# Moving three PSUM copies from ScalarE to VectorE in an FFT-attention and ternary-FFN layer

## The chip, the cores and the metric

The kernel runs on the 8 cores of one Trainium2 chip. Each core takes one of the 8 sequences of the batch and runs the same program; the cores exchange no data. The metric is the device time in microseconds of the slowest core.

A core's engines are TensorE (PE in the profile; its weight loads are PEld), VectorE (DVE), ScalarE (ACT), GpSimd (POOL) and SyncE (SP). Each works through its own instructions in order. ScalarE, GpSimd and SyncE also issue transfers from their instruction streams (ACTq, POOLq and SPq rows).

## The reference

One sandwich layer on x of shape (8, 2048, 2048), that is batch, positions and features:

```python
x = x + layernorm(attn(layernorm(x), W_q, W_kv, W_o))
x = x + layernorm(ffn(layernorm(x), W_fc, W_proj))

def attn(x):                      # 16 heads of 128
    q, kv = heads(x @ W_q.T), heads(x @ W_kv.T)
    qf, kvf = unit(fft(q)), unit(fft(kv))      # unit: divided by its 2-norm over the head
    kvf = cumsum(kvf, axis=positions)
    return merge(ifft(qf * kvf).real) @ W_o.T

def ffn(x):                       # hidden size 8192
    h = square(relu(x @ ternary(W_fc).T))
    return rms_norm(h) @ ternary(W_proj).T
```

`ternary` rounds a weight to -1, 0 or 1 times the mean absolute value of its group of 64.

## The kernel before

Activations lie with features on the 128 partitions and positions along the row. A sequence is worked in four groups of T = 512 positions, and a group's 2048 features are 16 tiles of 128x512, one head each. Matmuls are in bf16 and add up in PSUM, whose eight banks hold one 128x512 tile each. An FFT over a head of 128 is a matmul with a 128x128 cosine or sine matrix.

There is no planner. Python code emits the instructions of all engines in one order through a small class `Em`. `em.op` and `em.dma` derive the waits from the keys of the buffers read and written, and each engine runs its own instructions in the order of emission. An instruction that waits therefore holds everything behind it on its engine, transfers included. `em.op` has one more rule for keys that name PSUM banks: if the last reader was another engine, the new reader waits for it, so two engines never read a bank at the same time. `em.fence()` makes all engines wait for everything emitted so far.

The stages, in order:

- **Query stage** (loop at L509, four groups). LayerNorm of x, then the projection `proj` with W_q (called at L537), the rsqrt of the head norms `head_rsqrt` (L543), and the normed q written to memory.
- **kv stage** (loop at L582, four groups). `proj` with W_kv (L591), `head_rsqrt`, a running sum over positions, then for each head the forward transforms, the complex product, and its two parts a and b written to memory (a_scr, b_scr).
- **Output stage** (loop at L683, four groups). First the inverse loop: for each of 16 tiles ScalarE issues the loads of a (L687) and b (L690) into one of two buffers, TensorE does two matmuls (L695, L696) into one of two banks, and the result is copied out of PSUM into `vh_bf` (L699). Then the output projection: for each of 16 output tiles 16 matmuls (L710) into one of two banks, Square out of PSUM (L716), a copy out of PSUM into `a_bf` (L719), and two matmuls with a column of ones that add up the copy and the square for the LayerNorm (L722, L726). Then LayerNorm rows (`ln_rows`, L294 to L310), three VectorE passes over the whole group (L736, L741, L746), which write `vh_bf` and `a_bf` again, and the store of `vh_bf` to x2_scr (L749). The next x is loaded behind it (L734).
- **FFN stage** (loop at L777, four groups). Matmuls with W_fc (L817) and W_proj (L863).

In `proj` each of 16 output tiles is 16 matmuls (L365) into one of two banks, Square out of PSUM (L371), a copy out of PSUM (L374), and later a matmul that adds up the square (L353). TensorE may write a bank again once Square and copy have read it.

The ternary weights are made beside the attention. `tern_tile` (L426) emits the work for one tile of 128x2048: a load by SyncE, Abs and Sign on ScalarE (L435, L438), six VectorE instructions (L441 to L465), a store by GpSimd (L469). 128 of these, and then 64 transposes of W_proj (L490, stored at L495), stand in a list. `drain(n)` emits the next n at fixed places: 6 ahead of `proj` in the query stage (L531), 6 behind it (L542), 6 at the group's end (L550); 8 at each of three places in the kv stage (L594, L611, L661), the last ahead of the next group's `proj`; 10 at three places in the output stage. The 128 weight tiles run out in the second group of the kv stage, the transposes in the first group of the output stage.

Of the kernel before, what the change touches and what calls it, by code (L numbers as in the profile page):

```python
# [176 lines left out]
def build_nc():  # L177
# [29 lines left out]
    em = Em()  # L207
    es = ExitStack()
    with es:
# [49 lines left out]
        def c2(tile, c):  # L259
            return tile[:, c * T:(c + 1) * T]  # L260
# [84 lines left out]
        def proj(wsb, wkeys, src, src_key, pbks, pbkeys, dst, dst_key,  # L345
                 hsq_bank, hsq_key, sqb, sqkeys):
            w3 = wsb.rearrange("p (k m) -> p k m", m=D)
            sq_hold = [None] * NK
            pend = []

            def flush_stat():
                m, i = pend.pop(0)
                em.op("tensor", lambda h, m=m, i=i: h.matmul(  # L353
                    hsq_bank, thsel[:, m * H:(m + 1) * H], sqb[i],
                    start=(m == 0), stop=(m == NK - 1)),
                    reads=(sqkeys[i], "chsel"), writes=(hsq_key,))

            nsq = len(sqkeys)
            for m in range(NK):
                i = m % nsq  # L360

                def mmf(h, m=m, i=i):
                    last = None
                    for k in range(NK):
                        last = h.matmul(  # L365
                            pbks[i % 2], w3[:, k, m * P:(m + 1) * P],
                            c2(src, k), start=(k == 0), stop=(k == NK - 1))
                    return last
                em.op("tensor", mmf, reads=(src_key,) + wkeys,
                      writes=(pbkeys[i % 2],))  # L370
                em.op("scalar", lambda h, i=i: h.activation(  # L371
                    sqb[i], pbks[i % 2], AF.Square),
                    reads=(pbkeys[i % 2],), writes=(sqkeys[i],))
                em.op("scalar", lambda h, m=m, i=i: h.copy(  # L374
                    c2(dst, m), pbks[i % 2]),
                    reads=(pbkeys[i % 2],), writes=(dst_key,))
                pend.append((m, i))
                if len(pend) > min(2, nsq - 2) if nsq > 2 else len(pend) > 0:
                    flush_stat()
            while pend:  # L380
                flush_stat()
# [200 lines left out]
        for g in range(NG if PHASES >= 3 else 0):  # L582
# [29 lines left out]
            for c in range(NK):  # L612
                i = c % 2
# [69 lines left out]
        for g in range(NG if PHASES >= 4 else 0):  # L683
            gsl = slice(g * T, (g + 1) * T)
            for c in range(NK):
                i = c % 2
                em.dma("scalar", lambda h, c=c, i=i, gsl=gsl: h.dma_start(  # L687
                    out=abA[i][:, :], in_=a_scr[c * P:(c + 1) * P, gsl]),
                    reads=(f"as{g}_{c}",), writes=(f"abA{i}",))
                em.dma("scalar", lambda h, c=c, i=i, gsl=gsl: h.dma_start(  # L690
                    out=abB[i][:, :], in_=b_scr[c * P:(c + 1) * P, gsl]),
                    reads=(f"bs{g}_{c}",), writes=(f"abB{i}",))

                def invf(h, i=i):
                    h.matmul(bk(VP0 + i), tCi, abA[i][:, :], start=True, stop=False)  # L695
                    return h.matmul(bk(VP0 + i), tSi, abB[i][:, :], start=False, stop=True)  # L696
                em.op("tensor", invf,
                      reads=(f"abA{i}", f"abB{i}", "cdft"), writes=(f"vp{i}",))
                em.op("scalar", lambda h, c=c, i=i: h.copy(  # L699
                    c2(vh_bf, c), bk(VP0 + i)),  # L700
                    reads=(f"vp{i}",), writes=("vh_bf",))
            drain(10)
            w3o = wo_sb.rearrange("p (k m) -> p k m", m=D)
            for m in range(NK):
                i = m % 2

                def mmo(h, m=m, i=i):
                    last = None
                    for k in range(NK):
                        last = h.matmul(  # L710
                            bk(PA0 + i), w3o[:, k, m * P:(m + 1) * P],
                            c2(vh_bf, k), start=(k == 0), stop=(k == NK - 1))
                    return last
                em.op("tensor", mmo, reads=("vh_bf",) + WOK,
                      writes=(f"pa{i}",))
                em.op("scalar", lambda h, i=i: h.activation(  # L716
                    sq3_t[i][:, :], bk(PA0 + i), AF.Square),
                    reads=(f"pa{i}",), writes=(f"sq3{i}",))
                em.op("scalar", lambda h, m=m, i=i: h.copy(  # L719
                    c2(a_bf, m), bk(PA0 + i)),  # L720
                    reads=(f"pa{i}",), writes=("a_bf",))
                em.op("tensor", lambda h, m=m: h.matmul(  # L722
                    bkrow(SSUM), tones[:, :], c2(a_bf, m),
                    start=(m == 0), stop=(m == NK - 1)),
                    reads=("a_bf", "cones"), writes=("ssum",))
                em.op("tensor", lambda h, m=m, i=i: h.matmul(  # L726
                    bkrow(SSQ), tones[:, :], sq3_t[i][:, :],
                    start=(m == 0), stop=(m == NK - 1)),
                    reads=(f"sq3{i}", "cones"), writes=("ssq",))
            drain(10)  # L730
            ln_rows("ln2", bkrow(SSUM), bkrow(SSQ), ("ssum", "ssq"),
                    D, 2, gsl)
            bc_mm2(bc23, "bc23", bk(6), bk(7), "pbc6", "pbc7", None)
            em.dma("gpsimd", lambda h, g=g: h.dma_start(  # L734
                out=r3(x_bf3), in_=xsl(xT, g)), writes=("x_bf3",))
            em.op("vector", lambda h: h.tensor_tensor(  # L736
                r3(vh_bf), r3(a_bf),
                bc23[:, 0:T].unsqueeze(1).broadcast_to([P, NK, T]),
                op=ALU.mult),
                reads=("a_bf", "bc23"), writes=("vh_bf",))  # L740
            em.op("vector", lambda h: h.tensor_tensor(  # L741
                r3(a_bf), r3(vh_bf),
                bc23[:, T:2 * T].unsqueeze(1).broadcast_to([P, NK, T]),
                op=ALU.subtract),
                reads=("vh_bf", "bc23"), writes=("a_bf",))
            em.op("vector", lambda h: h.tensor_tensor(  # L746
                vh_bf[:, :], a_bf[:, :], x_bf3[:, :], op=ALU.add),
                reads=("a_bf", "x_bf3"), writes=("vh_bf",))
            em.dma("gpsimd", lambda h, g=g: h.dma_start(  # L749
                out=xsl(x2_scr, g), in_=r3(vh_bf)),  # L750
                reads=("vh_bf",), writes=(f"x2s{g}",))
            drain(10)
# [24 lines left out]
        for s in range(NG if PHASES >= 5 else 0):  # L777
# [20 lines left out]
            for oct_ in range(8):  # L798
# [9 lines left out]
                for m8 in range(8):  # L808
                    m = oct_ * 8 + m8
# [147 lines left out]
```

How the kernel before makes its waits and increments, by code:

```python
        def run(h, sems, wl=wl, fn=fn, eng=eng):  # L99
            for (k, n), v in wl.items():
                h.wait_ge(sems[(k, n)], v)
            fn(h).then_inc(sems[("e", eng)], 1)
# [18 lines left out]
        def run(h, sems, wl=wl, fn=fn, q=q, s=s):  # L121
            for (k, n), v in wl.items():
                h.wait_ge(sems[(k, n)], v)
            fn(h).then_inc(sems[("d", (q, s))], 16)
# [21 lines left out]
            def run(h, sems, wl=wl):  # L146
                for (k, n), v in wl.items():
                    h.wait_ge(sems[(k, n)], v)
```

## Time and profile before

| | us |
|---|---|
| median of the 2 timed runs | 6146.08 |
| lowest and highest of them | 5937.7, 6354.46 |
| profiled execution, its own time | 5916.78 |
| its span, slowest core (core 1) | 5915.1 |
| spans of the other cores | 5882.5 to 5910.4 |
| TensorE busy in the span | 3027.6 (51%) |
| VectorE busy | 2001.6 (34%) |
| ScalarE busy | 1084.9 (18%) |
| GpSimd busy | 239.0 (4%) |

The span runs from the first to the last instruction of a core; the execution's own time has 1.7 us around it. Times in rows are microseconds from the span's start, durations in the grouped rows are in nanoseconds where said. "Idle before" is the time an engine stood still ahead of an instruction, and the name behind the arrow is what ended it. In this execution the query stage runs from about 144 to 1290 us, the kv stage to 2719, the output stage to 3538 and the FFN stage to the end.

### The profile page before, as it was taken

How to read it: one execution, taken by the hardware profiler on the slowest of the kernel's cores; microseconds unless marked ns; L12 is line 12 of the kernel's file. 1: busy time of each engine (PE TensorE's matmuls, PEld its weight loads, DVE VectorE, ACT ScalarE, POOL GpSimd, SP SyncE). 2: the span in 40 equal slices, each digit the busy share in tenths (PEclk: the TensorE clock that was granted, in tenths of full speed). 3: DMA queues.
4: the chain of work that ended last, by engine and by line, in shares of the span. 5: the costliest groups of instructions: out<-in, count | busy, mean ns of one | idle time of the engine just before them, and what ended most of it. 6: DMA issues, size and time to landing. Idle time of an engine off the chain costs nothing.

```text
span 5915.1 us, 41773 instructions; the slowest of 8 cores (5882.5 to 5915.1 us)
## 1 busy us (share of the span) xinstructions
PE 3027.6 (51%) x12580; PEld 1191.7 (20%) x12580; DVE 2001.6 (34%) x2373; ACT 1084.9 (18%) x1337; POOL 239.0 (4%) x420
## 2 busy tenths in 40 slices
PE   0505040404032133420543458995899589958995
PEld 0101010101011011100111113342334233423342
DVE  5464655643784944050101112202220222022202
ACT  2323233312233221110111111100110011001100
POOL 0000000000010101010000000000000000000000
PEclk9857575757556565755876789997999799979997
DMA  7353535362443345456422217543754385438542
GB/s 179 93 160 106 153 107 147 122 155 82 129 141 114 103 133 121 130 127 153 96 54 57 50 40 138 105 144 112 139 104 143 114 139 103 143 108 143 103 144 98
DMA packets 895773, 699.41 MB, mean 118 GB/s; under 512 B 694466, under 2 KB 768578, under 8 KB 879170
## 3 DMA queue, kind: packets, MB, share of 16 engines
q1 hardware_dynamic: 746178, 386.17, 28.0%
q0 software_dynamic: 68096, 201.35, 11.3%
q10 hardware_dynamic: 81280, 109.21, 7.4%
q8 instruction: 107, 1.75, 0.1%
q14 instruction: 112, 0.92, 0.1%
HBM read 411.24 MB, written 159.51 MB: 96 GB/s over the span
## 4 chain that ended last, share of the span: by engine, by line
PE 46%; DMA 22%; DVE 14%; issue 9%; another core or an unknown queue 4%; ACT 3%; SPq 2%; ACTq 1%; DVEq 0%; POOLq 0%; POOL 0%
PE pall L817 16%; PE pall L863 15%; PE pall L365 5%; DMA arena<-pj_t 4%; PE pall L710 4%; DMA arena<-b_scr 4%; DVE arena L459 3%; DVE arena L441 3%; DMA pjT_t<-arena 3%; SPq L802 2%; DMA fc_t<-arena 2%; DMA arena<-rq_scr 2%; DMA pj_t<-arena 2%; DMA arena<-qn_scr 1%
## 5 line engine op out<-in xcount | busy, mean ns | idle before, releaser
L817 PE MATMUL pall<-arena 128*128 128x512 bf16 x4096 | 935.7, 382 | 44.0 <-DMA arena<-fc_t 44.0
L863 PE MATMUL pall<-arena 128*128 128x512 bf16 x4096 | 900.9, 383 | 30.5 <-DVE arena L871 26.6
L365 PE MATMUL pall<-arena 128*128 128x512 bf16 x2048 | 489.8, 395 | 602.9 <-DMA arena<-x_scr 217.1
L280 PE MATMUL pall<-arena,tones 128*1 128x512 bf16 x192 | 87.7, 465 | 861.0 <-DMA arena<-xT 636.5
L863 PEld LDWEIGHTS pall<-arena 128*128 128x128 bf16 x4096 | 403.7, 99 | 526.9 <-issue 54.7
L817 PEld LDWEIGHTS pall<-arena 128*128 128x128 bf16 x4096 | 382.5, 98 | 532.9 <-issue 113.2
L441 DVE TENSOR_REDUCE arena<-arena 128x32 f32<-128x2048 bf16 x128 | 292.0, 2281 | 485.5 <-ACT arena L435 485.4
L435 ACT ACTIVATE arena<-arena 128x2048 bf16<-128x2048 f32 x128 | 244.3, 1909 | 866.1 <-DMA pj_t<-arena 411.9
L365 PEld LDWEIGHTS pall<-arena 128*128 128x128 bf16 x2048 | 196.7, 101 | 868.9 <-issue 671.6
L294 DVE TENSOR_SCALAR rows<-pall 1x512 f32<-1x512 f32 x16 | 10.9, 679 | 1043.8 <-PE pall L726 794.7
L827 DVE TENSOR_TENSOR arena<-arena 128x512 bf16<-128x512 bf16 x256 | 108.7, 425 | 743.7 <-ACT arena L824 743.7
L871 DVE TENSOR_TENSOR arena<-pall,rows 128x512 bf16<-128x512 f32 x64 | 44.3, 692 | 909.7 <-PE pall L863 903.6
L284 ACT ACTIVATE arena<-arena 128x512 bf16<-128x512 bf16 x192 | 111.7, 623 | 1290.7 <-DVE arena L871 959.6
L617 PE MATMUL pall<-arena,tdft 128*128 128x512 bf16 x64 | 37.6, 587 | 577.0 <-DMA arena<-qn_scr 577.0
L824 ACT ACTIVATE arena<-pall 128x512 bf16<-128x512 f32 x256 | 152.8, 597 | 894.6 <-PE pall L817 869.8
L453 DVE TENSOR_TENSOR arena<-arena 128x2048 bf16<-128x2048 bf16 x128 | 293.4, 2292 | 13.6 <-DVE arena L450 0.3
L459 DVE TENSOR_TENSOR arena<-arena 128x2048 bf16<-128x2048 bf16 x128 | 292.4, 2285 | 0.0
L695 PE MATMUL pall<-arena,tdft 128*128 128x512 bf16 x64 | 37.5, 586 | 414.1 <-DMA arena<-b_scr 414.1
L438 ACT ACTIVATE arena<-arena 128x2048 bf16<-128x2048 f32 x128 | 242.5, 1895 | 0.0
L710 PE MATMUL pall<-arena 128*128 128x512 bf16 x1024 | 240.0, 389 | 3.9 <-ACT arena L699 3.9
L280 PEld LDWEIGHTS pall<-arena,tones 128*1 128x1 bf16 x192 | 17.9, 94 | 882.0 <-issue 877.8
L371 ACT ACTIVATE arena<-pall 128x512 bf16<-128x512 f32 x128 | 76.4, 597 | 586.6 <-PE pall L365 580.5
(93 smaller groups left out, 2213.7 us busy)
## 6 DMA issues: line engine op xcount, KB each, us to landing
arena<-wfc SPq DMA_DIRECT2D x64, 1024.0 KB, 5.6
arena<-wproj SPq DMA_DIRECT2D x64, 1024.0 KB, 5.9
arena<-pjT_t SPq DMA_DIRECT2D x256, 256.0 KB, 2.6
arena<-pjT_t ACTq DMA_DIRECT2D x256, 256.0 KB, 2.7
fc_t<-arena POOLq DMA_DIRECT2D x64, 512.0 KB, 3.6
pj_t<-arena POOLq DMA_DIRECT2D x64, 512.0 KB, 4.2
pjT_t<-arena POOLq DMA_DIRECT2D x64, 512.0 KB, 3.0
arena<-xT POOLq DMA_DIRECT2D x8, 2048.0 KB, 17.5
```

The lines of the kernel that those rows point to most:

```text
L284: em.op("scalar", lambda h, k=k, i=i: h.activation(sq_bufs[i], c2(src_tile, k), AF.Square), reads=(src_key,), writes=(sq_keys[i],))
L365: last = h.matmul(pbks[i % 2], w3[:, k, m * P:(m + 1) * P], c2(src, k), start=(k == 0), stop=(k == NK - 1))
L435: em.op("scalar", lambda h: h.activation(p_ab[j][:, :], p_w[j][:, :], AF.Abs), reads=(kw,), writes=(kab,))
L438: em.op("scalar", lambda h: h.activation(p_sgn[j][:, :], p_w[j][:, :], AF.Sign), reads=(kw,), writes=(ksg,))
L441: em.op("vector", lambda h: h.tensor_reduce(p_gs[j][:, :], p_ab[j].rearrange("p (g e) -> p g e", e=64), axis=AX.X, op=ALU.add), reads=(kab ...
L453: em.op("vector", lambda h: h.tensor_tensor(p_msk[j].rearrange("p (g e) -> p g e", e=64), p_ab[j].rearrange("p (g e) -> p g e", e=64), p_T ...
L459: em.op("vector", lambda h: h.tensor_tensor(p_ss[j].rearrange("p (g e) -> p g e", e=64), p_sgn[j].rearrange("p (g e) -> p g e", e=64), p_s ...
L710: last = h.matmul(bk(PA0 + i), w3o[:, k, m * P:(m + 1) * P], c2(vh_bf, k), start=(k == 0), stop=(k == NK - 1))
L802: lambda h, pi=pi, k=k, oct_=oct_: h.dma_start(out=pieces[pi][:, k * 1024:(k + 1) * 1024], in_=fc_t[oct_ * 1024:(oct_ + 1) * 1024, k * P:( ...
L817: last = h.matmul(bk(bi), pieces[pi][:, k * 1024 + m8 * P:k * 1024 + (m8 + 1) * P], c2(x3_bf, k), start=(k == 0), stop=(k == NK - 1))
L824: em.op("scalar", lambda h, bi=bi, er=er: h.activation(rt_t[er][:, :], bk(bi), AF.Relu), reads=(f"pb{bi}",), writes=(f"rt{er}",))
L863: last = h.matmul(bk(j8), stripe[si][:, j8 * P:(j8 + 1) * P], c2(h2, m), start=(m == 0), stop=(m == NMH - 1))
```

## The change

Three copies out of PSUM are emitted for VectorE (`tensor_copy`) instead of ScalarE (`copy`): the copy of `proj`, which serves the query and the kv stage (128 instructions), the copy of the inverse loop (64) and the copy of the output projection (64). What they read and write, their place in the order of emission and their keys stay the same. Square stays on ScalarE.

```diff
@@ -371,7 +371,7 @@
                 em.op("scalar", lambda h, i=i: h.activation(
                     sqb[i], pbks[i % 2], AF.Square),
                     reads=(pbkeys[i % 2],), writes=(sqkeys[i],))
-                em.op("scalar", lambda h, m=m, i=i: h.copy(
+                em.op("vector", lambda h, m=m, i=i: h.tensor_copy(
                     c2(dst, m), pbks[i % 2]),
                     reads=(pbkeys[i % 2],), writes=(dst_key,))
                 pend.append((m, i))
@@ -696,7 +696,7 @@
                     return h.matmul(bk(VP0 + i), tSi, abB[i][:, :], start=False, stop=True)
                 em.op("tensor", invf,
                       reads=(f"abA{i}", f"abB{i}", "cdft"), writes=(f"vp{i}",))
-                em.op("scalar", lambda h, c=c, i=i: h.copy(
+                em.op("vector", lambda h, c=c, i=i: h.tensor_copy(
                     c2(vh_bf, c), bk(VP0 + i)),
                     reads=(f"vp{i}",), writes=("vh_bf",))
             drain(10)
@@ -716,7 +716,7 @@
                 em.op("scalar", lambda h, i=i: h.activation(
                     sq3_t[i][:, :], bk(PA0 + i), AF.Square),
                     reads=(f"pa{i}",), writes=(f"sq3{i}",))
-                em.op("scalar", lambda h, m=m, i=i: h.copy(
+                em.op("vector", lambda h, m=m, i=i: h.tensor_copy(
                     c2(a_bf, m), bk(PA0 + i)),
                     reads=(f"pa{i}",), writes=("a_bf",))
                 em.op("tensor", lambda h, m=m: h.matmul(
```

## Rows read from the trace of the kernel before

**Rows 1.** The page's chain that ended last: shares of the span by line.

```profile
PE pall L817 16%; PE pall L863 15%; PE pall L365 5%; DMA arena<-pj_t 4%; PE pall L710 4%; DMA arena<-b_scr 4%; DVE arena L459 3%; DVE arena L441 3%; DMA pjT_t<-arena 3%; SPq L802 2%; DMA fc_t<-arena 2%; DMA arena<-rq_scr 2%; DMA pj_t<-arena 2%; DMA arena<-qn_scr 1%
```

**Rows 2.** Waits of PE, 2719 to 3538: total us, times, longest.

```profile
PE pall L695 <- DMA arena<-b_scr: 414.1, 64, 80.1
```

**Rows 3.** Timeline, output stage, group 1: start, us, instruction [idle before <-releaser].

```profile
2964.75 0.59 ACT L699 CAST arena<-pall 128x512 bf16<-128x512 f32 x1 [26.24 <-DMA x_scr<-arena]
2965.24 0.51 ACTq L690 DMA_DIRECT2D arena<-b_scr  x1
2972.08 0.58 PE L695 MATMUL pall<-arena,tdft 128*128 128x512 bf16 x1 [29.84 <-DMA arena<-b_scr]
...
3031.99 0.59 ACT L699 CAST arena<-pall 128x512 bf16<-128x512 f32 x1 [3.72 <-PE pall L696]
3032.47 0.40 ACTq L690 DMA_DIRECT2D arena<-b_scr  x1
3035.09 0.59 PE L695 MATMUL pall<-arena,tdft 128*128 128x512 bf16 x1 [3.25 <-DMA arena<-b_scr]
3036.25 0.59 ACT L699 CAST arena<-pall 128x512 bf16<-128x512 f32 x1 [3.67 <-PE pall L696]
3036.98 5.40 PE L710 MATMUL pall<-arena 128*128 128x512 bf16 x16 [0.88 <-ACT arena L699]
```

**Rows 4.** Windows: stretch, busy us of PE..POOL, PE clock, DMA share, GB/s.

```profile
2985.00:3035.00 50.00, 11.13 (x22) 1.50 (x22) 0.00 (x0) 6.45 (x11) 0.00 (x0) 0.50 0.21 63
2720.00:2770.00 50.00, 3.64 (x8) 0.55 (x8) 0.00 (x0) 1.76 (x3) 2.49 (x4) 0.50 1.04 197
2770.00:2845.00 75.00, 13.33 (x27) 1.93 (x27) 0.00 (x0) 7.62 (x13) 3.75 (x7) 0.50 0.66 156
```

**Rows 5.** Timeline, output stage, group 0: tile 3, and the projection's start.

```profile
2769.40 0.58 PE L695 MATMUL pall<-arena,tdft 128*128 128x512 bf16 x1 [11.32 <-DMA arena<-b_scr]
...
2844.23 2.29 PE L710 MATMUL pall<-arena 128*128 128x512 bf16 x5 [1.30 <-ACT arena L699]
```

**Rows 6.** Groups by shape: busy us, mean ns of one, idle before.

```profile
L374 ACT CAST arena<-pall 128x512 bf16<-128x512 f32 x128 | 74.2, 580 | 0.0
L633 DVE CAST arena<-pall 128x512 bf16<-128x512 f32 x64 | 44.2, 691 | 16.0 <-PE pall L623 15.1
```

**Rows 7.** Timeline, output projection: a longer wait, and one whole tile.

```profile
2857.50 0.38 PE L722 MATMUL pall<-arena,tones 128*1 128x512 bf16 x1 [1.61 <-ACT arena L719]
...
3044.22 3.63 PE L710 MATMUL pall<-arena 128*128 128x512 bf16 x16
3047.94 0.60 ACT L716 ACTIVATE arena<-pall 128x512 bf16<-128x512 f32 x1 [4.39 <-PE pall L710]
3048.43 0.58 ACT L719 CAST arena<-pall 128x512 bf16<-128x512 f32 x1
3049.16 0.38 PE L722 MATMUL pall<-arena,tones 128*1 128x512 bf16 x1 [1.31 <-ACT arena L719]
```

**Rows 8.** Timeline: a VectorE instruction behind one of ScalarE.

```profile
3129.54 0.63 ACT L307 ACTIVATE rows<-rows 1x512 bf16<-1x512 f32 x1
3130.27 0.68 DVE L310 TENSOR_TENSOR rows<-rows 1x512 bf16<-1x512 f32 x1 [1.64 <-ACT rows L307]
```

**Rows 9.** Timeline, query stage: first copy and last L465, groups 0 and 3.

```profile
232.41 0.58 ACT L374 CAST arena<-pall 128x512 bf16<-128x512 f32 x1
239.75 1.23 DVE L465 TENSOR_TENSOR arena<-arena 128x2048 bf16<-128x2048 bf16 x1
...
1083.08 0.57 ACT L374 CAST arena<-pall 128x512 bf16<-128x512 f32 x1
1090.82 1.23 DVE L465 TENSOR_TENSOR arena<-arena 128x2048 bf16<-128x2048 bf16 x1
```

**Rows 10.** Timeline, kv stage, group 1.

```profile
1757.65 1.23 DVE L465 TENSOR_TENSOR arena<-arena 128x2048 bf16<-128x2048 bf16 x1
...
1762.27 3.63 PE L365 MATMUL pall<-arena 128*128 128x512 bf16 x16
```

## The prediction

> **What bounds the kernel now.** I read the chain that ended last first, because it shows in one line whether a single engine sets the end. None does [rows 1]: the two large FFN matmuls (L817, L863) hold about a third, and the rest is spread over TensorE, transfers and VectorE work. The attention stages pass from one engine to the next, so what is worth something there must be read stage by stage. The change touches three of these stages and leaves the FFN stage alone.
>
> In the output stage TensorE's largest wait is the second load of the inverse transform, b_scr, 414 us in 64 waits [rows 2]. The timeline of one such loop shows why [rows 3]. ScalarE copies tile c out of PSUM at 3031.99, and only behind that copy does its queue issue b_scr for c+1, at 3032.47. TensorE starts on it at 3035.09, and the next copy follows at 3036.25. One turn is 4.26 us, of which the load takes 2.62. There are two buffers for a and b, but the copy stands in ScalarE's order between the issue for c and the issue for c+1, so the second buffer is never filled early. The DMA engines are not the limit there: their share is 0.21 [rows 4].
>
> **The inverse loop, groups 1 to 3.** With L699 on VectorE, the issues on ScalarE's queue wait only for the matmuls of c-2, which free the buffer. Nothing else stands in that queue until the loop is over. Two loads of a and two of b are then under way. One buffer still takes its 4.26 us (matmuls, issue, landing), but two buffers are in this turn, so a tile costs half. At the turn of a group the copy of tile 0 must wait for the x2 store, which reads the same buffer (26.24 us of ScalarE's idle time, 2964.75 [rows 3]). On VectorE it waits just as long, but tiles 0 to 3 are loaded by then. From there to the output projection it now takes 3036.98 - 2964.75 = 72.2 us.
>
> The new stretch: copies 0 and 1, then the matmuls of tiles 2 and 3, let the loads of 4 and 5 be issued about 2.4 us after the store. Their landing is slowed by the next x load, as now (2965.24 to 2972.08 is 6.8 us [rows 3]), so tile 4 starts near 9. Pair 6 and 7 comes 5 later, still partly slowed; four more pairs at 4.4 bring tile 14 to 31.5. Tile 15, its copy and the hop make 34. The gain is 38 a group less 1 for denser traffic, 37, and 111 for three groups. Bounds: 42 a group if the x load does not slow anything (126), and 26 if loads of different tiles do not overlap and each costs 3.0 us, 0.40 for the issue of a and 2.62 from the issue of b to its matmul: 9 + 12 x 3.0 + 1 = 46 (79 for three groups).
>
> **Group 0** runs beside the load of W_o and the transposes of W_proj. Up to tile 3 the engines are full (share 1.04 [rows 4]), TensorE waits 11.32 us for b_scr and a tile takes about 12.5. Behind it, twelve tiles take (2844.23 - 2769.40) / 12 = 6.2 us each [rows 5] at a share of 0.66 [rows 4]. With full engines I take only the bubble between two loads, 1 us a tile, 4 in all; in the second stretch I take 3.5 us a tile, 32. Together 36. Bounds: 7 if the loads get no more than their present rate anywhere, 61 if both stretches halve.
>
> The Trainium skill (DMA: Bandwidth & Descriptors, Queues, rings and completion order) states that each DMA engine goes round-robin between the queues that have work, and takes one queue's descriptors in ring order. By that rule a deeper queue gains no share where the engines are full; the trace's wait of 11.32 us for a small load beside W_o agrees with it. Counted that way the first stretch gives the 4 us that I took, without it 25.
>
> **The output projection.** A 128x512 copy out of PSUM costs 691 ns on VectorE (L633) against 580 on ScalarE (L374) [rows 6]. The larger loss is overlap. Square at 3047.94 and copy at 3048.43 overlap on ScalarE by 0.11 us, and the sum matmul waits for the copy until 3049.16 [rows 7]. The kernel's own rule for PSUM makes readers of one bank on two engines wait for each other, so the VectorE copy starts after Square has ended: 3047.94 + 0.60, plus 0.10 for a hop from ScalarE to VectorE (3129.54 + 0.63 to 3130.27 [rows 8]), plus 0.69, plus 0.12 to the matmul as now, is 3049.45. That is 0.30 us a tile, and TensorE waits in order behind it: 64 tiles lose 19 us, taken as 20. Bounds 16 and 35 for a hop of 0.05 or 0.35.
>
> **The query stage.** Ahead of each projection six tiles of ternary weight work are queued on ScalarE and VectorE. VectorE ends its last tile after ScalarE. Now the first copy goes at 232.41, where ScalarE is through. Moved, it stands behind VectorE's last L465, which starts at 239.75 and lets the next instruction go 1.15 later: 8.5 us late. TensorE has only two banks and stands still after two tiles until that copy, as it does now. The four groups give 8.5, 11.3, 10.9 and 8.9 (first and last in [rows 9]), 40 with the longer copy. Behind the projection stand ternary work, the rsqrt of the head norms and the next group, all in order, so I count it in full. Bounds 30 and 45, for a small part regained by transfers. Within the loop the copies are free: a tile of matmuls takes 3.6 us and VectorE is idle.
>
> **The kv stage** uses the same helper. Its group 1 starts late, on the load of x1; VectorE's last tile of ternary work starts L465 at 1757.65, so copy 0 is done by about 1757.65 + 1.15 + 0.69 = 1759.5, before TensorE needs its bank again at 1762.27 [rows 10]. Groups 2 and 3 start later still behind transposes, group 0 behind the load of W_kv. Nothing is lost, with 2.8 us to spare in group 1; without that cover it would be a few us, once. In the six groups with ternary work behind the projection ScalarE no longer has the last copy, which starts 0.49 us after Square [rows 7], and turns to that work so much sooner: 3 us gained.
>
> **The sum.** 111 + 36 - 20 - 40 + 3 = 90 us. The span of 5915.1 becomes 5825 and the profiled execution's 5916.8 about 5827. Its bounds added up: 79 + 7 - 35 - 45 + 2 = 8, and 126 + 61 - 16 - 30 + 3 = 144. The lower of the two timed runs shown, 5937.7, stands 21 us above the profiled one; the median of the two, 6146.08, averages it with one 7% longer that no row here explains. My number is for executions like the first: between 5827 and 5848, 5838.
>
> **Rivals.**
> Loads don't overlap: the queue serves one tile at a time in every stretch. Then 79 + 7 + 3 - 20 - 40 = 29 us are gained: 5888. For it speaks the full-engine stretch; against it the share of 0.21 in the later groups [rows 4], and that a and b already fly together there.
>
> The tails hide: if the query stage's late copies are caught up by the transfers behind them, the 40 falls away: a gain of 130, 5787. Against it: behind each projection the work is in order on the same two engines.
>
> TensorE's clock falls in the output projection: this is the way to a slower kernel. Its idle time before the sum matmul grows from 1.31 to 1.61 us a tile. The granted clock is 0.50, the lower level of 1.2 GHz, in the inverse loop with its long waits [rows 4]; in the projection a tile's 16 matmuls take 3.63 us at the upper level [rows 7]. If the wider gap brought them to the lower one, they would take twice that: 64 x 3.6 = 232 us, and 5916.8 - 90 + 232 = 6059, 2.4% slower. It decides only if nearly all tiles lose; from 90 us, 25 tiles, the gain is gone. Against it: one tile with an idle time of 1.61 us before it, at 2857.50, is followed by matmuls at full speed [rows 7]. The Trainium skill (TensorE: Matmul & The Clock Gate, HAM oscillation) describes such a loss from waits inside a matmul loop; the gap at 2857.50 does not show it.
>
> **How the numbers follow.** About 2% is what a measurement of this kernel can tell from no change, here 118 us. The forecast case (gain 60 to 118) has 0.62; loads without overlap, or a mix that gains 0 to 60, 0.16; hidden tails or a group 0 that halves, over 118, 0.15; the clock 0.05 and other losses 0.02. So faster 0.15, same 0.78, slower 0.07. The range takes in both bounds of the sum and the 21 us between profile and run: 5775 to 5915.
>
> **What would show it.** In the profile after: tiles of the inverse loop 2.1 to 2.5 us apart, b_scr issues ahead of the copy, TensorE's wait for b_scr down from 414 us to between 200 and 270; the sum matmul's wait 1.6 instead of 1.3 us; the query stage's first copies right behind L465, TensorE's four waits there 9 to 11 us longer; FFN and kv stages as long as before. The prediction is wrong if b_scr's landing doubles as the second pair flies, or if the clock falls in the output projection.

## The result, and the profile after

The kernel after is 1.2% faster: the ratio to the kernel before is 0.9884, with a 95% interval of 0.9834 to 0.9933, some 69 us (40 to 99). Within 2%, as forecast, but 90 us had been forecast, and the median of the 11 timed runs, 5990.28 us, lies outside the range of 5775 to 5915. In some executions of either kernel some cores are granted less clock, which lifts the medians of all runs (6210.04 for the kernel before in the same series); the ratio compares the others, five of 5853.96 to 5893.32 us after with three of 5937.7 to 5962.04 before.

The windows of the profile after show one such core, core 0, and behind it a core at the full clock, core 2, both in the query stage's first projection (columns as in [rows 4]; the third number from the end is the granted clock).

```profile
250.00:300.00 50.00, 50.00 (x184) 18.42 (x182) 6.92 (x10) 5.97 (x10) 0.00 (x0) 0.81 0.02 9
```

```profile
250.00:290.00 40.00, 39.36 (x173) 16.26 (x177) 7.61 (x11) 6.38 (x11) 0.00 (x0) 1.00 0.07 25
```

Cores 0, 1, 6 and 7 have 0.81 there, cores 2 to 5 have it in the FFN stage; in the projection blocks between, the granted clock is 0.93 or more on every core. Each stage below is therefore read from cores at the full clock: medians of all eight cores before, and after of cores 2 to 5 in the query stage, of all eight in the kv and output stages, and of cores 0, 1, 6 and 7 in the FFN stage. A `proj` block is the time from the start of its first matmul to the start of its last.

| us | before | after | change | predicted |
|---|---|---|---|---|
| query stage, `proj` block of a group (first to last L365) | 98.6 | 109 | +10.5, four times: +42 | +40 |
| kv stage, `proj` block of group 1 | 77.1 | 85.0 | +8 | 0 |
| kv stage, the other three blocks | 77.1 | 78.6 | +1.5 each: +4 | -3 in all |
| output stage, group 0, issue of W_o to first L710 | 123.1 | 87.2 | -36 | -36 |
| inverse loop, groups 1 to 3, issue of the x2 store to first L710 | 83.0 | 48.2 | -34.8 each: -104 | -111 |
| output projection, a group (first L710 to end of last L726) | 89.8 | 96.5 | +6.7 each: +27 | +20 |
| FFN stage | 2371 | 2373 | +2, not counted | 0 |
| sum | | | -59 | -90 |

The sum of the stages, 59 us, lies inside the interval of 40 to 99 that the ratio gives.

The total of the query stage also holds transfers that vary: outside the blocks it took 855 to 900 us on the eight cores of the one execution before. So the blocks are compared, not the stage totals.

**The inverse loop.** TensorE's waits in the output stage of core 0, answering [rows 2]: waiter, releaser, total us, times, longest.

```profile
PE pall L695 <- DMA arena<-b_scr: 200.9, 47, 73.6
PE pall L722 <- DVE arena L719: 112.0, 64, 2.1
PE pall L695 <- DVE arena L699: 75.4, 10, 23.5
```

The wait for b_scr is halved: 414.1 in core 1 before [rows 2], 422.4 in core 0. What is left of the stall at the turn of a group is now booked on the copy on VectorE (75.4 us in 10 waits, 23.5 the longest): it is the wait for the x2 store, told one instruction later. The timeline of group 1 shows the new turn, to be held against [rows 3]:

```profile
3029.12 0.58 PE L695 MATMUL pall<-arena,tdft 128*128 128x512 bf16 x1 [1.14 <-DMA arena<-b_scr]
3029.50 0.63 PE L696 MATMUL pall<-arena,tdft 128*128 128x512 bf16 x1
3030.22 0.33 ACTq L687 DMA_DIRECT2D arena<-a_scr  x1
3030.31 0.69 DVE L699 CAST arena<-pall 128x512 bf16<-128x512 f32 x1 [1.46 <-PE pall L696]
3030.63 0.40 ACTq L690 DMA_DIRECT2D arena<-b_scr  x1
3031.33 0.59 PE L695 MATMUL pall<-arena,tdft 128*128 128x512 bf16 x1 [1.20 <-DMA arena<-b_scr]
```

The issues at 3030.22 and 3030.63 stand right behind the matmuls, beside the copy and no longer behind it, and TensorE already has the next tile 0.70 us after the second issue: that is a load issued a turn earlier. A tile takes 2.2 us where it took 4.26.

**The output projection**, one tile, against the tile in [rows 7]:

```profile
3060.86 3.63 PE L710 MATMUL pall<-arena 128*128 128x512 bf16 x16
3064.69 0.60 ACT L716 ACTIVATE arena<-pall 128x512 bf16<-128x512 f32 x1 [5.30 <-PE pall L710]
3065.39 0.69 DVE L719 CAST arena<-pall 128x512 bf16<-128x512 f32 x1 [5.20 <-ACT arena L716]
3066.22 0.38 PE L722 MATMUL pall<-arena,tones 128*1 128x512 bf16 x1 [1.74 <-DVE arena L719]
```

From Square to the copy 0.70 us instead of 0.49, from there to the sum matmul 0.83 instead of 0.73: 0.31 us, as worked out. But Square itself starts 0.20 us after the block of matmuls ends (3060.86 + 3.63 = 3064.49), where it started 0.09 after it: another 0.11. The tile takes 5.89 us where it took 5.47.

**The query stage**, group 0 of core 2, against [rows 9]:

```profile
242.22 1.23 DVE L465 TENSOR_TENSOR arena<-arena 128x2048 bf16<-128x2048 bf16 x1
243.37 0.68 DVE L374 CAST arena<-pall 128x512 bf16<-128x512 f32 x1
244.17 0.14 PEld L365 LDWEIGHTS pall<-arena 128*128 128x128 bf16 x2 [43.78 <-issue]
244.20 5.46 PE L365 MATMUL pall<-arena 128*128 128x512 bf16 x16 [43.31 <-DVE arena L374]
```

The first copy stands directly behind the last instruction of the ternary weight work, 1.15 us after its start, and TensorE waits 43.31 us, until that copy is done. All four such waits are 178.3 us in this core; before they were 136.0, behind ScalarE's copy. The difference of 42 us is what the four blocks lost.

**The kv stage**, group 1 of core 2, against [rows 10]:

```profile
1811.13 3.63 PE L365 MATMUL pall<-arena 128*128 128x512 bf16 x16
...
1819.91 1.23 DVE L465 TENSOR_TENSOR arena<-arena 128x2048 bf16<-128x2048 bf16 x1
1821.05 0.68 DVE L374 CAST arena<-pall 128x512 bf16<-128x512 f32 x1
...
1821.88 5.10 PE L365 MATMUL pall<-arena 128*128 128x512 bf16 x15 [5.91 <-DVE arena L374]
```

The second tile's matmuls run at 1811.13; the third tile's must wait 5.91 us for the copy of the first, and then run for a while at a granted clock of 0.50, the lower level (1821.9 to 1824.8; 1.00 after it). The 15 matmuls that the profile has of it take 5.10 us, where 16 take 3.63: some 1.7 us more.

### The profile page after: what moved, and what is told of

Read it like the earlier page. It is cut to its first block, busy times and chain, and to the rows that moved or that the text cites. A ratio compares the mean times of both kernels' runs of the same rounds, so it can differ in the third digit from the quotient of the medians.

```text
span 5962.6 us, 42455 instructions; the slowest of 8 cores (5874.8 to 5962.6 us)
## 1 busy us (share of the span) xinstructions
PE 3096.3 (52%) x12337; PEld 1217.2 (20%) x12580; DVE 2179.0 (37%) x2629; ACT 956.3 (16%) x1081; POOL 239.0 (4%) x420
## 4 chain that ended last, share of the span: by engine, by line
PE 48%; DMA 17%; DVE 16%; issue 9%; another core or an unknown queue 4%; ACT 3%; SPq 2%; ACTq 0%; DVEq 0%; POOLq 0%; POOL 0%
PE pall L863 16%; PE pall L817 16%; PE pall L365 7%; PE pall L710 4%; DVE arena L459 3%; DVE arena L441 3%; DMA arena<-b_scr 2%; SPq L802 2%; DMA fc_t<-arena 2%; DMA arena<-qn_scr 2%; DMA arena<-rq_scr 2%; DMA arena<-rkv_scr 2%; DVE arena L604 1%; PE pall L793 1%
## 5 line engine op out<-in xcount | busy, mean ns | idle before, releaser
L863 PE MATMUL pall<-arena 128*128 128x512 bf16 x4016 | 967.7, 405 | 36.1 <-DVE arena L871 27.0
L817 PE MATMUL pall<-arena 128*128 128x512 bf16 x4008 | 935.3, 388 | 58.6 <-DMA arena<-fc_t 45.4
L365 PE MATMUL pall<-arena 128*128 128x512 bf16 x2004 | 483.0, 394 | 657.4 <-DMA arena<-x_scr 214.7
L863 PEld LDWEIGHTS pall<-arena 128*128 128x128 bf16 x4096 | 420.5, 103 | 582.6 <-issue 289.7
L817 PEld LDWEIGHTS pall<-arena 128*128 128x128 bf16 x4096 | 386.6, 99 | 547.2 <-issue 172.8
L365 PEld LDWEIGHTS pall<-arena 128*128 128x128 bf16 x2048 | 196.6, 101 | 917.9 <-issue 720.4
L617 PE MATMUL pall<-arena,tdft 128*128 128x512 bf16 x64 | 37.6, 587 | 577.9 <-DMA arena<-qn_scr 577.9
L374 DVE CAST arena<-pall 128x512 bf16<-128x512 f32 x128 | 88.5, 691 | 612.4 <-ACT arena L371 611.6
L710 PE MATMUL pall<-arena 128*128 128x512 bf16 x1001 | 241.9, 394 | 6.1 <-DVE arena L699 4.5
```

The lines of the kernel that those rows point to most:

```text
L365: last = h.matmul(pbks[i % 2], w3[:, k, m * P:(m + 1) * P], c2(src, k), start=(k == 0), stop=(k == NK - 1))
L710: last = h.matmul(bk(PA0 + i), w3o[:, k, m * P:(m + 1) * P], c2(vh_bf, k), start=(k == 0), stop=(k == NK - 1))
L817: last = h.matmul(bk(bi), pieces[pi][:, k * 1024 + m8 * P:k * 1024 + (m8 + 1) * P], c2(x3_bf, k), start=(k == 0), stop=(k == NK - 1))
L863: last = h.matmul(bk(j8), stripe[si][:, j8 * P:(j8 + 1) * P], c2(h2, m), start=(m == 0), stop=(m == NMH - 1))
```

## The experiments

**One move alone: e1 and e2.** e1 is the kernel before with the inverse loop's copy alone moved, e2 the kernel after with that one moved back.

```diff
-                em.op("scalar", lambda h, c=c, i=i: h.copy(
+                em.op("vector", lambda h, c=c, i=i: h.tensor_copy(
                     c2(vh_bf, c), bk(VP0 + i)),
```

> The kernel before with the copy of the inverse loop alone (L699) on VectorE; the copies of the projections (L374, L719) stay on ScalarE. Theory: the change's gain sits wholly in the inverse loop and its losses in the two other moved copies. Then the inverse loops are as short as in the kernel after (groups 1 to 3 from 82.8 to about 48 us each, group 0 from 123 to about 87), a tile of the output projection keeps its 5.47 us, query and kv stages keep their 1283 and 1421 us, and the whole is about 140 us faster than before: a ratio of about 0.976. Rival: the inverse loop's gain is partly bought by the other moves (ScalarE free of the projection's copies), or is given back later in the stage: then the ratio lies near that of the kernel after, 0.988, or above it.

> The kernel after with the copy of the inverse loop (L699) back on ScalarE: only L374 and L719 are moved. Theory: the losses are additive and all come from these two lines: query stage +44 us against before, kv stage +12, output projection +6.7 us for each of four groups (27), inverse loops as before (82.8 us in groups 1 to 3): about 83 us slower than before, 1.4%. Rival: part of the loss of the query and kv stages comes from the faster inverse loop or from the execution itself; then these stages are not longer here than before, or by much less.

e1: ratio 0.9857, interval 0.9729 to 0.9985, and 5808.95 us in the profiled execution, 108 less than before. The output stage is 684.6 us against 828.2 (-144), with inverse loops of 48.2 to 48.5 and 86.6 us, an output projection of 5.467 us a tile, and `proj` blocks of 98.6 to 99.5 and 76.7 to 77.3 us (here and below medians of the eight cores, by group, unless said). The stage gains what the theory said; of the whole, 36 us less is seen. The core that ended last in e1, core 6, spent 907 us of the query stage outside the blocks, where it spent 855 before; the median of the eight spans fell by 132 us. The interval alone does not settle that e1 beats the kernel after; the stages do.

e2: 6001.75 us, 85 above the profiled execution before, with 83 expected. The blocks of the query stage are 109.2 to 109.7 us, those of the kv stage 78.3 to 78.6 and 86.0 in group 1, the output tile 5.894, the inverse loops as before (83.3 to 83.8, group 0 125.3). The losses come from L374 and L719 alone and add up with the gain.

**Where the query stage's loss sits: e3.**

```diff
-                em.op("vector", lambda h, m=m, i=i: h.tensor_copy(
+                em.op("scalar" if m < 2 else "vector", lambda h, m=m, i=i: (
+                    h.copy if m < 2 else h.tensor_copy)(
                     c2(dst, m), pbks[i % 2]),
```

> The kernel after, but the first two copies (m = 0, 1) of each call of proj run on ScalarE again, all later ones on VectorE. Theory: the loss of the query stage is the place of the first copy in VectorE's order, behind the last tile of the ternary weight work, and nothing else; with two copies on ScalarE TensorE's two banks are freed as before. Then the query stage is back from about 1329 to about 1283 us, the proj block of a group from 109 to 98.5 us, and the kv stage's group 1 from 85 to 77 us, while the rest of the kv stage's loss, 0.11 us a tile, stays. Rival: the loss is the dearer VectorE copy and the wait between the two engines in every tile; then the blocks stay at 109 and 85 us.

On the cores at full clock (0, 1, 6, 7) a block of the query stage takes 98.9 to 102.7 us, median 100, and on the same cores group 1 of the kv stage 78.4 (median) against 85.0, the other groups 78.0 to 78.7. Group 0 of core 0, timeline (lines behind L374 are one higher here), and TensorE's waits in the stage:

```profile
230.06 0.58 ACT L374 CAST arena<-pall 128x512 bf16<-128x512 f32 x1
230.38 1.23 DVE L466 TENSOR_TENSOR arena<-arena 128x2048 bf16<-128x2048 bf16 x1
230.52 0.61 ACT L371 ACTIVATE arena<-pall 128x512 bf16<-128x512 f32 x1
230.78 5.53 PE L365 MATMUL pall<-arena 128*128 128x512 bf16 x16 [32.89 <-ACT arena L374]
```

```profile
PE pall L365 <- ACT arena L374: 136.7, 4, 34.8
```

TensorE is let go at 230.78 while VectorE has a whole weight tile still ahead of it. The four waits are back at 136.7 (135.6 in this core before). So some 36 of the 42 us, and 6.6 of the 8 in group 1 of the kv stage, are the place of the first copies in VectorE's order, not what a copy costs there; about 1.4 us a block remain.

**The 0.11 us ahead of Square: e4 and e10.** In the kernel after, ScalarE's Square waits for three things: the matmul, VectorE's copy of two tiles before from the same bank, and its own Square of two tiles before, which writes the same buffer. In the kernel before it waits for the matmul alone; there, the copy between two Squares on ScalarE carried the wait on its own engine. The profile lists as many semaphores for them: one before, three after. e4 takes the wait for VectorE's old copy out of the kernel after. TensorE has written the bank again since that copy, and waited for it, so Square needs no wait of its own for it. `fresh` holds the banks that were read since they were written; "..." stands for lines left out, here and in the edits below.

```diff
+        self.fresh = set()
...
-                if lr and lr[1] != eng:
+                if lr and lr[1] != eng and r in self.fresh:
...
+                self.fresh.add(r)
...
+            self.fresh.discard(w)
```

> The kernel after, without the ScalarE Square's wait for VectorE's copy of the tile two before it from the same PSUM bank. The wait asks for something that TensorE has already waited for, since it wrote the bank again in between; the wait of the VectorE copy for the Square of its own tile stays. Theory: a tile of the output projection lost 0.32 us by the lost overlap and the slower copy, and 0.11 more by this second wait, which comes with its own cost though it is always met. Then the time from the last matmul of a tile to Square falls from 0.58 to 0.485 us, a tile from 5.89 to 5.78 us (7 us in four groups), and a tile of the kv projection from 4.88 to 4.77 (about 7 us in all groups). Rival: the 0.11 us are contention of the two engines at PSUM; then the tile stays at 5.89.

e10 goes the other way: the kernel before, with a wait put on Square. Each tile of `a_bf` gets a name of its own, in place of one for the whole buffer. No copy then waits for the copy before it, and Square must itself wait for its own engine's Square of two tiles before.

```diff
-                    reads=(f"pa{i}",), writes=("a_bf",))
+                    reads=(f"pa{i}",), writes=(f"abf{m}",))
...
```

> The kernel before, with one name for each tile of a_bf in place of one name for the whole buffer; engines, order and work are as before. It has one effect on the waits of the output projection: Square (L716) must wait, besides the matmul of its tile, for its own engine's Square of two tiles before, long done, since no copy before it carries that wait any more. Theory: each further wait of an instruction costs 0.055 us though it is met. In the kernel after, Square has two more waits than before (VectorE's copy and its own engine) and starts 0.11 later; with one of them gone it started 0.055 later. Then Square starts here 0.53 us after the last matmul's start instead of 0.476, and a tile takes 5.52 instead of 5.467 us (3.5 us in four groups). Rival: the lag comes from the copies on VectorE and its reads of PSUM; then nothing changes here and a tile stays at 5.467.

One tile of each, first e4 (its lines are three higher), then e10 (one higher):

```profile
3056.45 3.63 PE L713 MATMUL pall<-arena 128*128 128x512 bf16 x16
3060.23 0.60 ACT L719 ACTIVATE arena<-pall 128x512 bf16<-128x512 f32 x1 [5.24 <-PE pall L713]
```

```profile
3053.96 3.63 PE L711 MATMUL pall<-arena 128*128 128x512 bf16 x15
3057.74 0.60 ACT L717 ACTIVATE arena<-pall 128x512 bf16<-128x512 f32 x1 [4.45 <-PE pall L711]
3058.23 0.58 ACT L720 CAST arena<-pall 128x512 bf16<-128x512 f32 x1
3058.95 0.38 PE L723 MATMUL pall<-arena,tones 128*1 128x512 bf16 x1 [1.37 <-ACT arena L720]
```

Square waits for two semaphores in both, and starts 0.15 us after the block's end (3060.23 - 3060.08, 3057.74 - 3057.59), between the 0.09 of one wait and the 0.20 of three. A tile takes 5.838 us in e4 where it took 5.894, and 5.520 in e10, whose copies never left ScalarE, where it took 5.467 (medians). e4's expectation was half wrong: it named one wait for 0.11 us and won back 0.056. Each further wait, though long met, costs 0.055 us, and the two make the 0.11; nothing is left for the rival, contention at PSUM. The blocks of the kv stage without cover show the same: 77.5 us in e4 (groups 0, 2 and 3 together) against 78.6 after.

**Is it the second buffer? e5 and e6.** e1 with one, and with four, buffers each for a and b. The edit is that of e5; e6 has `NAB = 4`.

```diff
-        abA = [ar.bf16(T) for _ in range(2)]
-        abB = [ar.bf16(T) for _ in range(2)]
+        NAB = 1
+        abA = [ar.bf16(T) for _ in range(NAB)]
+        abB = [ar.bf16(T) for _ in range(NAB)]
...
```

> The kernel with only the inverse loop's copy on VectorE (e1), with one buffer for a and one for b instead of two. Theory: the gain of the inverse loop is the second buffer, which the copy's place in ScalarE's queue had kept empty; neither the copy's engine nor its duration is worth anything. Then with one buffer a tile is back at about 4.26 us (a turn of matmuls, issue and landing), the loops of groups 1 to 3 at about 80 us each against 48, and the output stage near 790 to 830 us. Rival: part of the gain is the free ScalarE queue or the copy itself; then the loop stays well below 70 us even with one buffer.

> The kernel e1 (only the inverse loop's copy on VectorE), with four buffers each for a and b. Theory: the loop is bound by the latency of a load, as many tiles as there are buffers in one turn of some 4.3 us. Then four buffers bring a tile of groups 1 to 3 from 2.1 to about 1.1 us or to what bounds next (two issues on ScalarE's queue, 0.82 us a tile, or TensorE at its lower clock), and a loop from 48 to about 35 us: some 40 us in three groups. Rival: the queue delivers a tile's 256 KB at a rate of its own, about one tile in 2.1 us whatever is queued; then the tile stays at 2.0 to 2.2 us and only the start of a loop gains, 2 to 4 us each.

Two turns of e5 in group 1:

```profile
2967.81 0.33 ACTq L689 DMA_DIRECT2D arena<-a_scr  x1
2967.90 0.69 DVE L701 CAST arena<-pall 128x512 bf16<-128x512 f32 x1 [3.51 <-PE pall L698]
2968.22 0.40 ACTq L692 DMA_DIRECT2D arena<-b_scr  x1
2971.09 0.58 PE L697 MATMUL pall<-arena,tdft 128*128 128x512 bf16 x1 [3.36 <-DMA arena<-b_scr]
```

With one buffer the issue is as early after the matmuls as in e1, the copy as far off the queue, and yet a tile takes 4.2 to 4.4 us again. The loops of groups 1 to 3 take 74.0 to 75.1 us and group 0 121.6. In groups 1 to 3 that is 8 less than before, two tiles' worth: the first loads no longer stand behind the copy that waits for the x2 store. All the rest of the gain, some 27 us a loop, is the second buffer. In e6 (one execution) the loops take 33.7 to 35.1 us, group 0 74.0, and the output stage 637 us; the last tiles come about 1.0 us apart, those beside the x load still 2.3. So with two buffers the time from a load's issue to its use bounds the loop, and a queue that gave one tile in 2.1 us is refuted.

**The waits in order that remain: e7, e8 and e9.** e7 is e1 with the sum matmuls of the output projection one tile later, and with those of the kv stage's `proj` (L353, the sums of the square) one tile later as well; e8 has four buffers too.

```diff
-                if len(pend) > min(2, nsq - 2) if nsq > 2 else len(pend) > 0:
+                if len(pend) > max(1, min(2, nsq - 2)):
...
+                if m:
+                    sums(m - 1)
+            sums(NK - 1)
...
```

The first pair is in `proj`; `sums(m)` holds the two matmuls that were L722 and L726.

> The kernel e1 with the sum matmuls of the output projection issued one tile later (those of tile m behind the matmuls of tile m + 1), and the square sums of the kv projection one tile later as well. Theory: in both loops TensorE stands still in its order for Square and copy of the tile just computed (1.3 us in the output projection, 0.8 in the kv projection), and with one tile in between that work lies beside 3.6 us of matmuls. Then a tile of the output projection goes from 5.47 to about 4.0 us (90 to 100 us in all), one of the kv projection from 4.77 to about 3.9 (45 to 58 us), and the whole is 230 to 300 us faster than before: a ratio of 0.95 to 0.96. Rival: the wait moves to the free bank, since only two banks take turns, or the denser matmuls are granted less clock: then a tile stays above 5 us and the whole is within 2% of e1.

> Kernel e7 with four buffers each for a and b. Theory: the gains add: e7's and the 40 us that four buffers give in the inverse loop (or 6 to 12 if the queue's rate bounds it). A ratio to the kernel before of 0.94 to 0.96. Rival: denser loads take the DMA engines from the load of W_o in group 0 or from the x loads, and it is no faster than e7.

e8, one tile of the output projection (L710 and L714 are its sum matmuls, L724 the 16 of a tile):

```profile
3052.32 3.63 PE L724 MATMUL pall<-arena 128*128 128x512 bf16 x16
3055.88 0.38 PE L710 MATMUL pall<-arena,tones 128*1 128x512 bf16 x1
3056.09 0.38 PE L714 MATMUL pall<-arena,tones 128*1 128x512 bf16 x1
3056.40 3.63 PE L724 MATMUL pall<-arena 128*128 128x512 bf16 x16
```

TensorE no longer stands still: 4.082 us a tile in both, 68 us a group against 89.8, 87 us in all. Blocks of the kv stage fall from 77.1 to 63.2 us, 56 in all, but the stage only from 1421 to 1391 in e7 and 1394 in e8. The output stage of e7 is 614.0 us against e1's 684.6; its runs give no ratio. e8 took 5651.82 us in its profiled execution, where the fastest run of the kernel before beside it took 5930.23: about 0.95, without an interval.

The gain given back showed in group 0. From the last sum matmul to the store of x2, e8 takes 54 us where it was 20.5 before (e7: 38):

```profile
2859.81 0.53 POOL L495 DMA_DIRECT2D pjT_t<-arena  x1 [7.53 <-DMA arena<-pj_t]
2860.34 1.17 POOL L743 DMA_DIRECT2D arena<-xT  x1
2875.50 4.42 DVE L755 TENSOR_TENSOR arena<-arena 128x8192 bf16<-128x8192 bf16 x1 [28.77 <-DMA arena<-xT]
```

The load of x stands on GpSimd's queue behind the stores of the transposed W_proj, each of which waits for its transpose. e9 takes only these stores off that queue:

```diff
-                    em.dma("gpsimd", lambda h: h.dma_start(
+                    em.dma("sync", lambda h: h.dma_start(
                         out=pjT_t[m * P:(m + 1) * P, :], in_=pt_buf[0][:, :]),
```

> Kernel e8 (late sums, four buffers) with the stores of the transposed W_proj (L495) on SyncE's queue instead of GpSimd's; the transposes that they wait for are on SyncE's queue already. Theory: with a faster group 0 the output stage runs into a new wait: the load of x for the residual stands on GpSimd's queue behind four such stores, each waiting about 8 us for its transpose, and the time from the last sum matmul of group 0 to the store of x2 grew from 20.5 us before to 54 in e8. With the stores off that queue it goes back to about 21 to 26 us, the output stage from 576 to about 545, and the whole is about 30 us faster than e8. Rival: the transposes and the load of x share the same DMA engines, so the load lands late anyway, or the transposes' end moves into the start of the FFN stage: then the 54 us shrink by less than 10, or the FFN stage or the tail before it grows by as much.

Group 0's stretch is back at 20.5 us, the output stage at 554 instead of 576. But the kv stage fell from 1394 to 1285 us as well, which was not expected. GpSimd's waits from 1280 to 2690 in core 0, first in the kernel before, then in e9:

```profile
POOL pjT_t L495 <- DMA arena<-pj_t: 407.3, 47, 25.5
POOL a_scr L655 <- DVE arena L646: 136.8, 58, 3.8
```

```profile
POOL a_scr L655 <- DVE arena L646: 468.6, 62, 158.3
```

For 407 us of these 1410 GpSimd's queue stood on transposes, with the stores of a and b (L655, L658) behind it. In e8 it was 418. In e9 the queue waits for the work instead. The smaller part of the gain against e8 is in the transform loops of groups 2 and 3 (first to last L617), which take 100 us each instead of 113. The larger part is at the end of these groups: from the last L617 to the next projection it takes 27 us instead of 71, and to the load of W_o 22 instead of 68. All transposes use one buffer, so each waits for the store of the one before it, and the load of x1 for the next group (L588) stands behind them on SyncE's queue. Ahead of the last group's projection in core 0 it is issued at 2402.26 in e8, 54 us after the last store of b, and TensorE waits 68.56 us for it; in e9 it is issued at 2336.17, 21 us after that store, and TensorE waits 34.53:

```profile
2402.26 0.48 SPq L588 DMA_DIRECT2D arena<-x_scr  x1
```

```profile
2336.17 0.37 SPq L588 DMA_DIRECT2D arena<-x_scr  x1
```

e9 is the fastest kernel here: ratio 0.9138 to the kernel before, interval 0.8963 to 0.9312, 5532.29 us in its profiled execution.

## Why the prediction was right or wrong

**The number.** The step that put 5990.28 outside the range is the last of the sum: "My number is for executions like the first". Two runs were shown, one of them 7% longer; it was set aside because no row explained it, and neither the number nor the range allowed for more of its kind. The five executions named above lie 16 to 55 us above 5838 and inside the range; the median of all 11 does not. In the sum itself 59 us of gain stand against 90. Of the 31 that are missing, 15 are in the kv stage, where a wait was put at nothing, 7 in the output projection, 7 in the inverse loops and 2 in the query stage.

**Inverse loop, groups 1 to 3: right, 7 us too much.** The mechanism (the copy stood between two issues, the second buffer was empty) is shown by e5 and e6; 104 us measured against 111. The pairs beside the x load were the part guessed.

**Group 0: 36 us as forecast, but by another split, so the total is luck.** I gave the stretch with full engines 4 us and the second 32. In core 0 the first three tiles take 20.5 us instead of 38.8, a gain of 18, and from there to the projection it takes 57.2 instead of 74.1, a gain of 17. Three times TensorE's wait for b_scr beside the load of W_o in the kernel after (core 0):

```profile
2806.29 0.58 PE L695 MATMUL pall<-arena,tdft 128*128 128x512 bf16 x1 [5.39 <-DMA arena<-b_scr]
2812.69 0.58 PE L695 MATMUL pall<-arena,tdft 128*128 128x512 bf16 x1 [5.39 <-DMA arena<-b_scr]
2820.34 0.58 PE L695 MATMUL pall<-arena,tdft 128*128 128x512 bf16 x1 [6.64 <-DMA arena<-b_scr]
```

A tile takes 6.4 to 7.7 us in these rows, and up to 8.6 while the engines stay full, against 12 to 15 before. The load of W_o became slower for it: its pieces land 36 us after their issue instead of 31 (medians), and the engines are full for about 60 us instead of 49. That cost nothing: W_o is needed only behind the loop.
**Output projection: the term was too small, 27 us for 20.** The lost overlap and the longer copy came out at 0.31 us, against 0.30. What is missing is the 0.11 us for two more waits on Square, which e4 and e10 show. The rule on PSUM readers was read in the code, but only for the copy, not for the next Square, whose two further waits were put at nothing.

**Query stage: right.** 42 us in the blocks against 40; e3 shows the cause.

**kv stage: wrong, 12 us lost in the blocks where 3 were to be gained.** The step that failed is "before TensorE needs its bank again at 1762.27". With two banks it is the third tile that needs the first one's bank, and 1762.27 is the fourth. Two more rows of that timeline of the kernel before:

```profile
1752.72 3.63 PE L365 MATMUL pall<-arena 128*128 128x512 bf16 x16
...
1757.50 3.63 PE L365 MATMUL pall<-arena 128*128 128x512 bf16 x16
```

These are the second and the third tile. Against 1757.50 a copy done at 1759.5 is 2 us late, not 2.8 early. In the execution after VectorE was some 2.5 us further behind as well (its last L465 15.0 us after the first tile's start, before 12.4), and the first two tiles were done 1.3 us sooner: 5.8 of the 5.91. The other groups lose 1.5 us each, which is Square's 0.11 us a tile over 15 tiles. The 3 us that ScalarE was to gain are not seen: the whole stage is 14 us longer (1421 to 1434).

**The rivals.** Loads without overlap: refuted by the turn of 2.2 us and by e6. Tails that hide: refuted, the blocks are longer by all of it, and e2 as a whole is slower by the sum of its losses. The clock in the output projection: refuted. TensorE's wait ahead of the sum matmul grew to 1.74 us, the 16 matmuls of every tile shown still take 3.63 us, and the granted clock over the projections is 0.95 to 0.99 (before 0.97 to 0.98).

## What to carry to other kernels

A copy's cost on another engine is the small part of moving it; the large part is its place in that engine's order, and in the order that it leaves. Here the one move that let a queue issue loads ahead gained about 140 us, and the two that put a copy behind other work, or parted two readers of one bank, gave back 81 by the same table. Before costing a cover, count the buffers: with two banks, tile m + 2 waits for tile m. And look for an issue that waits at the head of a queue shared with others: moving 64 stores from GpSimd's queue to SyncE's brought 120 us from e8 to e9 (profiled executions), more than the whole change.

## What the runs showed of the hardware

- A further semaphore wait on a ScalarE instruction, long met, costs 0.055 us: Square starts 0.09, 0.15 and 0.20 us after the matmuls with one, two and three waits.
- The same 128x512 copy is 0.69 us on VectorE and 0.58 on ScalarE, but behind a Square on ScalarE, on the same bank, the sum matmul is 0.31 us later with it on VectorE.
- More loads in a queue took a larger share of full DMA engines (6.4 to 8.6 us a tile instead of 12 to 15), at the cost of the big load beside them (its pieces landed after 36 us instead of 31).
- The granted clock has stretches at 0.81, neither 0.50 nor 1.00, in which a block of the query stage takes 119 to 121 us instead of 109. Cores 0 and 1 of a die had it while cores 2 and 3 of the same die ran at 1.00 (255 to 285 us). The Trainium skill (TensorE: Matmul & The Clock Gate, Seeing it yourself) lists this third level (13/16) as one that holds for a whole die; the rows here show it on two cores of a die at a time.
